# Banded attention on one core: score products of two batches side by side on different strips of rows

**Trace summary.** How to read it: one execution, slowest core, us unless ns; L and a number is a source line. 1 busy time by engine, 2 the same in 40 slices (tenths; PEclk the granted TensorE clock), 3 DMA queues, 4 the chain that set the end, 5 groups by cost and what they waited for, 6 DMA issues and landing times.

```text
span 1357.4 us, 20014 instructions
## 1 busy us (share of the span) xinstructions
PE 1086.6 (80%) x6726; PEld 679.7 (50%) x6790; DVE 746.0 (55%) x1954; ACT 438.8 (32%) x828; POOL 549.0 (40%) x565
## 2 busy tenths in 40 slices
PE   4766886678400999999997699999998989999986
PEld 3544553555200899998896233343334343333443
DVE  2456655575540455565664565476767675565551
ACT  1211122112000444443342233244435353443543
POOL 0047777777775000067300244163626363430110
PEclk9855555555555999998897766599989998787998
DMA  9995111111111577788764011011101111010000
GB/s 376 400 354 140 51 47 47 47 51 49 50 51 62 163 208 202 210 236 219 199 182 139 20 28 36 7 40 32 40 26 40 32 37 34 26 32 1 9 1 17
DMA packets 141603, 133.65 MB, mean 98 GB/s; under 512 B 11072, under 2 KB 126016, under 8 KB 141120
## 3 DMA queue, kind: packets, MB, share of 16 engines
q1 hardware_dynamic: 125120, 98.77, 23.3%
q0 software_dynamic: 16384, 33.59, 8.6%
HBM read 58.91 MB, written 73.40 MB: 97 GB/s over the span
## 4 chain that ended last, share of the span: by engine, by line
PE 37%; issue 18%; POOL 8%; DVE 4%; DVEq 1%; ACT 1%; POOLq 0%; DMA 0%; ACTq 0%
PE ps L552 8%; PE ps L530 7%; POOL yk L1246 6%; PE ps L514 4%; PE ps L683 2%; PE ps L604 2%; PE ps L612 2%; PE ps L540 2%; PE ps L624 2%; PE ps L657 2%; PE ps L594 2%; PE ps L647 1%; DVEq L891 1%; DVE mx L1139 1%; POOL moe_in L1207 1%
## 5 line engine op out<-in xcount | busy, mean ns | idle before, releaser
L1246 POOL DMA_INDIRECT yk<-moe_out,idxall x256 | 243.8, 952 | 227.0 <-DMA moe_out<-yo 152.1
L1207 POOL DMA_INDIRECT moe_in<-xs_tok,idxall x256 | 251.0, 980 | 77.2 <-issue 76.9
L1139 DVE TENSOR_REDUCE mx<-ps 128x2 f32<-128x384 f32 (+1 forms) x256 | 159.2, 623 | 143.6 <-PE ps L612 141.1
L829 ACT ACTIVATE pT<-ps 128x512 f32<-128x512 f32 (+1 forms) x256 | 138.0, 541 | 193.3 <-PE ps L624 142.3
L1204 POOL TENSOR_TENSOR rstd<-ve,mhalf 128x4 f32<-128x4 f32 x16 | 16.6, 1034 | 410.4 <-DVE ve L915 410.4
L552 PE MATMUL ps<-wd,hT 64*128 x832 | 113.2, 290 | 6.2 <-issue 5.2
L552 PEld LDWEIGHTS ps<-wd,hT 64*128 64x128 f32 x832 | 102.8, 198 | 10.7 <-issue 7.7
L612 PE MATMUL ps<-qk 32*128 32x192 f16 (+1 forms) x512 | 105.1, 290 | 1.3 <-DVE qk L1154 0.9
L604 PE MATMUL ps<-band,identb 128*128 128x512 bf16 x218 | 99.5, 456 | 5.6 <-issue 4.2
L530 PE MATMUL ps<-wu,xTb 128*128 x832 | 101.3, 276 | 2.0 <-issue 2.0
L530 PEld LDWEIGHTS ps<-wu,xTb 128*128 128x128 f32 x832 | 99.2, 196 | 3.9 <-issue 3.8
(11 more groups left out here) (210 smaller groups left out, 1662.2 us busy)
## 6 DMA issues: line engine op xcount, KB each, us to landing
moe_in<-wd SPq DMA_DIRECT2D x52, 512.0 KB, 9.9
xin<-moe_in SPq DMA_DIRECT2D x52, 512.0 KB
moe_out<-yo SPq DMA_DIRECT2D x52, 512.0 KB, 3.7
wu<-in_up SPq DMA_DIRECT2D x1, 5120.0 KB, 20.6
wd<-in_down SPq DMA_DIRECT2D x2, 2560.0 KB, 26.4
moe_in<-xs_tok,idxall POOLq DMA_INDIRECT x256, 2.2
yk<-moe_out,idxall POOLq DMA_INDIRECT x256
x1all<-in_x SPq DMA_DIRECT2D x8, 256.0 KB, 6.4
```

Source lines behind the costliest of these rows:

```text
L829: act.activation(pT[:, n % 6, 0:width], turned_bank(n)[:, 0:width], ACT.Exp, scale=1.0 / HD ** 0.5).then_inc(s_pT, 1)
L1139: dve.tensor_reduce(mx[:, 2 * a2:2 * a2 + 2, t, r:r + 1], src, AX.X, ALU.max).then_inc(s_mx, 1)
L1207: pool.indirect_dma_start(xs, bass.IndirectOffsetOnAxis(ap=idxall[:, b, t, k:k + 1], axis=0), xs_tok[:, b % 3, t, :], None).then_inc(l_sca ...
L1246: pool.indirect_dma_start(yk[:, n % 4, k, :], None, ys[0:groups * GP * P], bass.IndirectOffsetOnAxis(ap=idxall[:, b, t, k:k + 1], axis=0)) ...
```

**Old kernel.**

| | before |
|---|---|
| time, median of 3 | 1349.35 us |
| profiled execution, its own time | 1359.25 us |
| its span | 1357.4 us |
| TensorE busy | 1086.6 us (80%) |
| VectorE busy | 746.0 us (55%) |
| ScalarE busy | 438.8 us (32%) |
| GpSimd busy | 549.0 us (40%) |
| mean granted TensorE clock | 0.771 |
| plain score products (L612) | 512, 105.1 us |
| turned score products, L624 | 384, 83.5 us |

**Computes.**

```python
x = x + linear_attention(layernorm(x))          # L0_attn
x = x + mixture_of_experts(layernorm(x))        # L0_ffn: 160 experts, top 8
x = x + banded(layernorm(x))                    # L1_attn
x = x + real(ifft(fft(layer input) @ w)) + bias # L1_ffn

def banded(h):
    q, k, v = h @ Wq.T + bq, h @ Wk.T + bk, h @ Wv.T + bv    # 16 heads of 8
    scores = q . k / sqrt(8), -inf where |i - j| > 64
    return (softmax(scores) @ v) @ Wo.T + bo
```

**Change tried.** A slot's products go through one function, `products`, that is called between the slot's masks and the rest of the work of all batches. It issues the first product of each unit, then the second of each, turned before plain. A table, `STRIPS`, gives another order to the plain units of a tile, so that the plain unit of a slot lies on another strip than the turned unit. VectorE's code isn't edited, but takes the same `score_unit` for the place of its result.

```diff
--- before.py
+++ after.py
@@ -88,9 +88,13 @@
 KEYS = (1, 3, 2)
 
 
+
+STRIPS = (0, 1, 3, 2, 0, 1, 2, 3, 2, 3, 1, 0, 2, 3, 0, 1)
+
+
 def score_unit(n):
 
-    return n // 16, n % 16 // 4, n % 4
+    return n // 16, n % 16 // 4, STRIPS[n % 16]
 
 
 def quad(q):
@@ -603,33 +607,44 @@
                         pe.wait_ge(s_mx, w - 1)
                     pe.matmul(scores_bank(w), identb[:, :], band2[:, :, :], start=True, stop=False)
 
-            def scores(b, n):
+            def score_product(b, n, k):
                 w = SCORES * b + n
                 a2, t, r = score_unit(n)
                 lo, hi, off = window(t)
                 rows = slice(32 * r, 32 * r + 32)
-                for k in range(2):
-                    last = pe.matmul(scores_bank(w)[:, k * WIN + off:k * WIN + off + hi - lo],
-                                     qk[rows, b % 2, 2 * a2 + k, t * P:(t + 1) * P], qk[rows, b % 2, 4 + 2 * a2 + k, lo:hi],
-                                     start=False, stop=(k == 1))
-                last.then_inc(f_sc, 1)
-
-            def turned_scores(b, u):
+                last = pe.matmul(scores_bank(w)[:, k * WIN + off:k * WIN + off + hi - lo],
+                                 qk[rows, b % 2, 2 * a2 + k, t * P:(t + 1) * P], qk[rows, b % 2, 4 + 2 * a2 + k, lo:hi],
+                                 start=False, stop=(k == 1))
+                if k == 1:
+                    last.then_inc(f_sc, 1)
+
+            def turned_product(b, u, half):
                 n = UNITS * b + u
                 q, k = divmod(u, UPG)
-                for half, (g, r) in enumerate(quad(q)[2 * (k % 2):2 * (k % 2) + 2]):
-                    rows = slice(32 * r, 32 * r + 32)
-                    if k < 6:
-                        m = KEYS[k // 2]
-                        last = pe.matmul(turned_bank(n)[:, half * WIN:(half + 1) * WIN],
-                                         qk[rows, b % 2, 4 + g, m * P - HALF:m * P + HALF],
-                                         qk[rows, b % 2, g, (m - 1) * P:(m + 1) * P], start=False, stop=(half == 1))
-                        continue
+                g, r = quad(q)[2 * (k % 2) + half]
+                rows = slice(32 * r, 32 * r + 32)
+                if k < 6:
+                    m = KEYS[k // 2]
+                    last = pe.matmul(turned_bank(n)[:, half * WIN:(half + 1) * WIN],
+                                     qk[rows, b % 2, 4 + g, m * P - HALF:m * P + HALF],
+                                     qk[rows, b % 2, g, (m - 1) * P:(m + 1) * P], start=False, stop=(half == 1))
+                else:
                     for part, key, at in ((slice(0, HALF), 0, 0), (slice(HALF, P), SEQ - HALF, SEQ - P)):
                         last = pe.matmul(turned_bank(n)[part, half * P:(half + 1) * P],
                                          qk[rows, b % 2, 4 + g, key:key + HALF], qk[rows, b % 2, g, at:at + P],
                                          start=False, stop=(half == 1))
-                last.then_inc(f_sT, 1)
+                if half == 1:
+                    last.then_inc(f_sT, 1)
+
+            def products(slot):
+
+                turned = [(b, o) for b, o in under_way(slot) if 0 <= o < UNITS]
+                plain = [(b, o - SCORES_0) for b, o in under_way(slot) if 0 <= o - SCORES_0 < SCORES]
+                for half in range(2):
+                    for b, u in turned:
+                        turned_product(b, u, half)
+                    for b, n in plain:
+                        score_product(b, n, half)
 
             def context(b, q, n):
 
@@ -658,10 +673,6 @@
                 last.then_inc(done, 1)
 
             def banded(b, o):
-                if 0 <= o < UNITS:
-                    turned_scores(b, o)
-                if 0 <= o - SCORES_0 < SCORES:
-                    scores(b, o - SCORES_0)
                 for g in range(NG):
                     for n in range(4):
                         if o == UPG * g + CONTEXT[n]:
@@ -737,6 +748,7 @@
             for slot in range(FIRST_C, UNITS * (NB - 1) + LAST_C + 1):
                 for b, o in under_way(slot):
                     masks(b, o)
+                products(slot)
                 for b, o in under_way(slot):
                     banded(b, o)
```

**Estimate beforehand.** TensorE was taken to bound the kernel from 760 us on. Pairing saves 48 us there, about two thirds kept: 1349 - 32 = 1317 us, in a range of 1298 to 1338.

**After the run.** The kernel now needs 2.8% less time.

The kernel after takes 1312.28 us (1307.07 to 1315.52, 3 runs) against 1349.35 us; the ratio is 0.972, with a 95% interval of 0.9667 to 0.9772. The times of both kernels spread from run to run: a second comparison gave 1320.68 us (4 runs) against 1340.71 us (13 runs), ratio 0.9888 (0.9783 to 0.9993), and a gain of 20 us instead of 37. All ratios here compare the faster state of the runs alone, those within 1.5% of the fastest of their kernel.

What follows compares the result with a forecast made beforehand.

Steps and rivals of the forecast that it cites:

- TensorE sets the pace of the third stage: From 760 us to the end TensorE bounds the kernel: busy 91.08 of 100 us in 960 to 1060, VectorE 65.08.
- Pairs start together, 0.32 us for four products: Adjacent turned and plain products on different strips take 0.32 us; pairing saves 0.27 a slot, 0.2 if adjacent on one strip.
- "After the change all are" paired: Of slots with both kinds, 4 of 10 with one batch and about 2 of 22 with two were paired; then all.
- 48 us on TensorE at full clock: Total saved on TensorE by pairing turned and plain products in all slots: 48 us, more at the granted clock of 0.88.
- its own two terms: Newly paired slots: 6 x 8 = 48 at 0.2 us and 20 x 7 = 140 at 0.27 us.
- Two thirds of it kept, the rest lost to VectorE: About two thirds of 48 us reach the end; VectorE's share rises from 65 to some 72 of 100 us, binding in bursts.
- the waits for the limits stay or grow: TensorE's waits for limits that VectorE writes, 13.5 us before, lie in VectorE's order and do not shrink.
- The slower end, through half-clock time: More waits bring some 100 us more at half clock, costing 50 us; end about 1355 us, chance of slower 0.07.

**Why the prediction was right.**

The main cause of the gain is that the turned and the plain products of a slot run side by side on TensorE when they lie on different strips and stand next to each other. In a slot of four equal products they take 0.32 us instead of 0.53 on one strip. With the products moved behind the masks but kept on one strip, the 22 slots in which two batches meet take 39.45 us a batch at full clock and without waits, about as before (39.35); with different strips 36.74. With the strips alone and the products left where they were it is 39.19. The whole third stage, less its waits and put to full clock (an estimate), says the same: 470 us before, 481 in the new place on one strip, 462 with the strips alone, 448 and 444 in two traces with both. Neither half of the change does it alone.

- **TensorE sets the pace of the third stage.** Right. It is busy 512.02 of 566 us after, and the time that its products lost came off the end.
- **Pairs start together, 0.32 us for four products.** Right. It was read from a few slots that the old order already paired, and it held in the slots of 32 rows by 128 columns. Adjacent ones on one strip gained 0.16 to 0.23 us where 0.2 was taken, parted ones about 0.26 (a slot from 1.69 to 1.43) where 0.27 was. The Trainium skill, "TensorEngine Tiling (Array Packing)", Key Properties, states that different tiles can load weights and multiply in parallel; the trace agrees, with starts 0.00 us apart.
- **"After the change all are" paired.** This step failed. Eight of a batch's 32 slots have corner products of 32x64, and those don't run beside the plain products of 32x128: with the strips alone changed, two such slots took 1.87 and 2.55 us as before (1.88 and 2.55). The alternating order makes them longer, by 0.20 to 0.22 us each, 8 x 0.21 = 1.7 us a batch: with both turned products ahead of both plain ones the kernel took 1303.34 us, and the same 22 slots 35.47 us. The Trainium skill states in the same page and section that changing the tiling mode drains TensorE; this trace agrees, 0.71 us with three changes of shape among the products against 0.49 with one.
- **48 us on TensorE at full clock.** Too large, for that reason (its own two terms add up to 47.4). The corner slots had been given 13 to 15 of it and lost about 12 instead, which leaves 20 to 22, an estimate from these slots. The traces give as much: the 22 slots gained 2.6 to 3.2 us a batch, 18 to 22 over seven batches (the spread comes from records of masks that some traces lack). In the first ten slots the new strips alone gave 0.77 us, less 0.44 for two corners: 0.33, 3 over eight batches. Together 21 to 25 us, an estimate from these rows.
- **Two thirds of it kept, the rest lost to VectorE.** The size was near by luck: the 48 were not there to be lost. VectorE did bind in places, the waits for its reduction rose from 3.6 to 9.3 us. That the waits for the limits stay or grow was wrong, they fell (13.5 to 9.8 us, and 11.1 to 6.6). All waits of the stage together stayed, 52.7 and 52.2 us, in the second pair of traces 54.8 and 54.9.
- **The slower end, through half-clock time.** It did not come, and the clock helped the measured difference instead. The first two traces have 199 and 153 us at half clock; unchanged and run again the kernels had 131 and 139, and their third stages were 23.1 us apart. With waits taken off and half-clock time put to full clock, the stages are 22 us apart in the first pair and 26 in the second (470 and 448, 470 and 444), an estimate. So about 22 to 26 of the 37.07 us are shorter work. The remainder fits executions that fell out differently: half-clock spells, which only the traces show, and stages ahead of the third that took 13 to 14 us more in the second pair. A second comparison of times has the kernels 20 us apart (1340.71 and 1320.68).

The forecast of 1317 us, 32 less, was thus near by luck: an overestimate of the work was cut by a discount whose reason was only partly there, and the three first runs of the kernel before, at 1349.35 us, stood above the median of the next 20 (1343.99) and 13 (1340.71).

What stays open is why the kernel with the products in the new place but on one strip had six of its ten runs above 1370 us and up to 1459.97 us, at a mean granted clock of 0.699 in that run against 0.941 in its fastest. Its one trace, at 1346.98 us, has a 75 us spell at half clock; that the others had more of this is likely, but was not traced. Nor was it tried whether the shape of the products keeps the clock low. Open is also why the kernel with the products in the new place and the old strips took 1353.15 us, although its third stage, put to full clock and without waits, is 7 us shorter than before.
